# Moving the re-read residual rows from the hidden buffer to the turned-input buffer between two mixture-of-experts loops

## The chip, the cores and the metric

One core of a Trainium2 chip runs the whole program. The metric is the device time of one execution in microseconds (us). Before the change three runs took 798.75, 800.14 and 802.21 us, with a median of 800.14 us.

## What is computed

Everything is float32. A graph layer comes first, then a mixture of experts (MoE) that runs twice over the same weights:

```python
x = x + adj @ (layernorm(x) @ weight) + bias         # 1354 x 512
z = layernorm(x)
for _ in range(2):                                   # LOOPS
    zn = z * rsqrt(mean(z * z) + 1e-6) * norm_w
    combine = combine_weights(zn)     # 4 groups of 2 experts; the 2 best groups, 1 expert in each
    h = silu(einsum('td,efd->tef', zn, w1))          # 8 experts, 512 -> 1024
    y = einsum('tef,edf->ted', h, w2)                # 1024 -> 512
    z = z + einsum('ted,te->td', y, combine)
out = x + z
```

The kernel computes an expert only for the tokens that are routed to it.

## The kernel before

**Tiles.** The 1354 tokens are 11 tiles (`n_tiles`) of 128 rows. A float32 product is three TensorE products of fp32r parts (high by high, high by low, low by high), so each operand exists as a rounded "hi" part, written by ScalarE, and a "lo" part, written by VectorE. An expert `k` (0 to 7 in the first loop, 8 to 15 in the second) takes its first `M` = 3 tiles of tokens in order of token number: GpSimd gathers their rows from the rows in HBM (`zg`), VectorE scales them, TensorE turns them, and the turned hi and lo parts go to `xT`, in the SBUF tensor `area`. The hidden product runs over 8 blocks into PSUM; `silu` on ScalarE and `h_lo` on VectorE write the hidden values into `hT`. The second product gives three y tiles, t = 0, 1, 2, of 24 matmuls each. VectorE weights each (`take_y`, into `y_out`, which raises `s_yt`), and GpSimd adds its rows in HBM by an indirect accumulating DMA (`add`, into `zg[1]` in the first loop), which raises `s_add` by 16 when it has landed. An expert with more than 384 tokens has an overflow path that uses other parts of `area`. Tokens come in ascending order, so y tile t holds no token below number 128 t: z tile 0 can only be touched by y tile 0 of an expert, z tile 1 by y tiles 0 and 1.

**Between the loops.** Expert 7 is the last of the first loop. After its y tiles the new z is read back and routed anew:

- SP queue (lines 393 to 402): after the weight loads of experts 8 and 9 it waits until all 24 adds have landed, then loads the 11 z tiles into `z_in`, each with its own semaphore `s_zin[i]`; then it stores the reciprocal root mean squares (`rrms`) per group of tiles.
- TensorE (lines 838 to 862): it waits for the last `take_y`, runs 42 matmuls whose result nobody reads (`idle(42)`, 512 columns each, into the second y bank), and then for each tile i turns z tile i (`turn_z`, four transposes), runs `idle(2)` and computes the routing logits of tile i - 1 (`logits`, 8 small matmuls). Counts for routing (`running`, `running_all`) follow, then the turning of expert 8's inputs (`turn_x`).
- ScalarE (lines 652 to 686): four conversions of expert 8's second weights (`w2_hi`, which wait for the last y tile), then for each tile `copy_zT` (PSUM to SBUF, for the logits) and `square`, then the exponentials, then `x_hi` of expert 8 into `area`. Ahead of its first `silu` (expert 8, `k == E`) it waits for `s_zout`.
- GpSimd (lines 468 to 486): behind the last add into `zg[1]` it adds the old z, tile by tile, from `z_in` to the result `out` (`s_zout`), then waits for the stored `rrms` and gathers the rows of expert 8.
- VectorE: the lo parts of expert 8's second weights, then routing for each of four groups of up to three tiles.

`z_in` lives in `hT` (line 102). `hT` is read by the y products of expert 7, so no z tile can come in ahead of their end. The order on every queue is written out by hand.

Of the kernel before, what the change touches and what calls it, by code (L numbers as in the profile page):

```python
# [8 lines left out]
F32 = mybir.dt.float32  # L9
# [13 lines left out]
def adj_ffn_program(nc, N, x, adj_t, gnn_w, gnn_b, norm_w, w_route, w1, w2, out):  # L23
# [21 lines left out]
    with ExitStack() as ctx:  # L45
# [53 lines left out]
        xT = [area[:, h * KD * MT:(h + 1) * KD * MT].rearrange("p (k n) -> p k n", n=MT) for h in range(2)]  # L99
        xT_ov = [area[:, XO + h * KD * P:XO + (h + 1) * KD * P] for h in range(2)]  # L100
        hT_ov = [area[:, HO + h * KF * P:HO + (h + 1) * KF * P] for h in range(2)]
        z_in = hT_flat.bitcast(F32)
        hid_ov = zT[:].rearrange("p b n -> p (b n)")

        w_norm = sb("w_norm", [P, D], F32)
# [209 lines left out]
        @block.sync  # L315
        def _(sp):
            def load_x(i):
                if i >= XR:
                    sp.wait_ge(s_xn, i - XR + 1)
                sp.dma_start(x_raw[i % XR], x[i * P:(i + 1) * P, :]).then_inc(s_x[i % XR], 16)  # L320

            def load_adj(i):
                if i >= 2:
                    sp.wait_ge(s_adjl, i - 1)
                sp.dma_start(adj_raw[i % 2], adj_t[i]).then_inc(s_adj[i % 2], 16)

            def load_residual(i):
                b = i % 2
                if i < 2:
                    sp.wait_ge(s_xnT, n_tiles)  # L330
                else:
                    sp.wait_ge(s_sumst[b], 16 * (i // 2))
                sp.dma_start(half[:, b, :], x[i * P:(i + 1) * P, :]).then_inc(s_res[b], 16)

            def load_w1(k, c):
                sp.dma_start(part(raw1, c), w1[k % E, c]).then_inc(s_r1[c], 16)

            def load_w2(k, c):
                sp.dma_start(part(raw2, c), w2[k % E, c]).then_inc(s_r2[c], 16)

            def store_sum(i):
                sp.wait_ge(s_x1, i + 1)
                sp.dma_start(out[i * P:(i + 1) * P, :], half[:, i % 2, :]).then_inc(s_sumst[i % 2], 16)

            for i in range(XR):
                load_x(i)
                if i == 1:
                    for k in range(KD):
                        sp.dma_start(gw_raw[:, k * D:(k + 1) * D], gnn_w[k * P:(k + 1) * P, :]).then_inc(s_gw[k], 16)
            sp.wait_ge(s_made, 1)  # L350
            load_adj(0)
            load_adj(1)
            sp.dma_start(bias[:], gnn_b.partition_broadcast(P)).then_inc(s_const, 16)
            sp.dma_start(w_norm[:], norm_w.partition_broadcast(P)).then_inc(s_const, 16)
            sp.dma_start(wr[:], w_route.rearrange("k p n -> p k n")).then_inc(s_const, 16)
            sp.dma_start(norm_col[:], norm_w.rearrange("(k p) -> p k", p=P)).then_inc(s_const, 16)
            for i in range(XR, n_tiles):
                load_x(i)
            for rows in zg:
                for c in range(TOK, ROWS, P):  # L360
                    sp.dma_start(rows[c:c + P, :], xin[:, 0, :]).then_inc(s_padz, 16)
            sp.dma_start(out[TOK:, :], xin[:, 0, 0:D]).then_inc(s_padz, 16)
            for rows in wt:
                sp.dma_start(rows[TOK:, :].rearrange("(t p) e -> p t e", p=P),
                             xin[:, 0, 0:PADS * E].rearrange("p (t e) -> p t e", e=E)).then_inc(s_padz, 16)
            load_residual(0)
            load_residual(1)
            load_adj(2)
            sp.wait_ge(s_xn, n_tiles)
            sp.wait_ge(s_gwl, KD)  # L370
            for c in range(CH):
                load_w1(0, c)
            for i in range(n_tiles):
                if i + 3 < n_tiles:
                    load_adj(i + 3)
                b = i % 2
                sp.wait_ge(s_zrow, i + 1)
                for rows in zg:
                    sp.dma_start(rows[i * P:(i + 1) * P, :], zbuf[:, b, :]).then_inc(s_zst[b], 16)
                if i < n_tiles - 1:  # L380
                    store_sum(i)
                if i + 2 < n_tiles:
                    load_residual(i + 2)
                if i == n_tiles - 3:
                    for c in range(CH):
                        sp.wait_ge(s_w1l, c + 1)
                        load_w1(1, c)
                    sp.wait_ge(s_adjl, n_tiles)
                    for c in range(CH):
                        load_w2(0, c)  # L390

            for L in range(LOOPS):
                if L > 0:
                    sp.wait_ge(s_add, 16 * M * E)
                    for i in range(n_tiles):
                        sp.dma_start(z_in[:, i * D:(i + 1) * D], zg[L][i * P:(i + 1) * P, 0:D]
                                     ).then_inc(s_zin[i], 16)
                    for q, tiles in enumerate(groups):
                        sp.wait_ge(s_rr, q + 1)
                        for i in tiles:  # L400
                            n = n_tiles * L + i
                            sp.dma_start(zg[L][i * P:(i + 1) * P, D:D + 1], rrms[:, n:n + 1]).then_inc(s_rst, 16)
                sp.wait_ge(s_ct, NQ * (L + 1))
                sp.dma_start(ct[L], CT[:]).then_inc(s_ctst, 16)
                sp.wait_ge(s_ctst, 16 * (L + 1))
                sp.dma_start(total[:], ct[L][:, TOK - 1:TOK].rearrange("e o -> o e")).then_inc(s_tot, 16)

                def load_counts(e):
                    sp.dma_start(cb[:, e % 3, :], ct[L][e].partition_broadcast(P)).then_inc(s_cb[e % 3], 16)

                for t in range(M):
                    sp.wait_ge(s_xin[t], 16 * (E * L + 1))
                for e in (1, 0, 2):
                    load_counts(e)
                if L == 0:
                    store_sum(n_tiles - 1)
                sp.wait_ge(s_wts, L + 1)
                sp.dma_start(wt[L][0:TOK, :].rearrange("(i p) e -> p i e", p=P), wts[:]).then_inc(s_wst, 16)
                for e in range(E):
                    k = E * L + e  # L420
                    if k + 1 < E * LOOPS:
                        for c in range(CH):
                            sp.wait_ge(s_w2l, CH * k + c + 1)
                            load_w2(k + 1, c)
                    if 1 <= e and e + 2 < E:
                        sp.wait_ge(s_yt, M * (k - 1) + 1)
                        load_counts(e + 2)
                    if k + 2 < E * LOOPS:
                        for c in range(CH):
                            sp.wait_ge(s_w1l, CH * (k + 1) + c + 1)  # L430
                            load_w1(k + 2, c)

            for b in range(2):
                sp.wait_ge(s_zst[b], 32 * ((n_tiles + 1 - b) // 2))
                sp.wait_ge(s_sumst[b], 16 * ((n_tiles + 1 - b) // 2))
            sp.wait_ge(s_padz, 16 * (2 * PADS + 3))
            sp.wait_ge(s_wst, 16 * LOOPS)
            sp.wait_ge(s_rst, 16 * n_tiles)
            sp.wait_ge(s_add, 16 * M * E * LOOPS)
            sp.wait_ge(s_zout, 16 * n_tiles)  # L440
            sp.nop().then_inc(s_done, 1)

        @block.gpsimd
        def _(pool):
# [8 lines left out]
            def token(k, t):  # L453
                return idx[:, k % 3, t:t + 1]
# [13 lines left out]
            for L in range(LOOPS):  # L468
# [14 lines left out]
                for e in range(E):  # L483
# [49 lines left out]
                    for t in range(M):  # L533
                        pool.wait_ge(s_yt, M * k + t + 1)
                        if L == 0:
                            add(zg[1], token(k, t), y_out[:, t, :], s_add)
                        else:
                            pool.wait_ge(s_add, 16 * (M * k + t))
                            add(out, idx_out[:, k % 3, t:t + 1], y_out[:, t, 0:D], s_add)
# [4 lines left out]
        def _(act):  # L544
# [107 lines left out]
            for L in range(LOOPS):  # L652
# [17 lines left out]
                if L == 0:  # L670
                    w2_hi(first, CH - 1)
                ready(ACT.Silu, 2)
                for t in range(M):
                    x_hi(first, t)
                for e in range(E):
                    k = first + e
                    if e > 0:
                        w2_hi(k, 0)
                        w2_hi(k, 1)
                    if k == E:  # L680
                        act.wait_ge(s_zout, 16 * n_tiles)
                    for fb in range(KF):
                        silu(k, fb)
                        if e > 0 and fb < 2:
# [22 lines left out]
        def _(pe):  # L707
# [128 lines left out]
            for L in range(LOOPS):  # L836
                first = E * L
                if L > 0:
                    pe.wait_ge(s_yt, M * first)
                    pe.wait_ge(s_w1l, CH * (first + 1))  # L840
                    idle(42)
                    for i in range(n_tiles + 1):
                        n = n_tiles * L + i
                        if i < n_tiles:
                            turn_z(n)
                            idle(2)
# [519 lines left out]
```

## Time and profile before

| | |
|---|---|
| median of three runs | 800.14 us |
| the profiled execution | 800.44 us |
| its span in the profile | 798.6 us |
| TensorE matmul busy | 763.5 us (96%) |
| VectorE, ScalarE, GpSimd busy | 540.8 us (68%), 340.3 us (43%), 255.6 us (32%) |
| DMA | 136.28 MB, mean 171 GB/s |
| chain that ended last | TensorE 87%, VectorE 6%, DMA 3% |
| stretch between the loops | 448.0 us (last y matmul of expert 7) to 495.4 us (first hidden matmul of expert 8) |

Times in the trace are counted from the start of the span. Idle matmuls count as busy, so the busy share of TensorE says nothing of its useful work between the loops. The chain of waits is followed back from the last instruction, so what stands in it sets the end.

### The profile page before, as it was taken

The page shows a single profiled execution, that of the slowest core. Times are in us where ns is not written, and L with a number is a line of the kernel's source. Part 1 is how long each engine was busy: PE and PEld are TensorE (multiplying, and loading weights), DVE is VectorE, ACT ScalarE, POOL GpSimd, SP SyncE. Part 2 cuts the span into 40 slices and gives each one's busy share as a digit, 9 for nine tenths or more (in the row PEclk, how much of TensorE's full clock was granted, in tenths as well). Part 3 has the DMA queues.
Part 4 walks back from the last instruction along what each step waited for, and adds up shares of the span by engine and source line. Part 5 has one row for each costly group of instructions (what it writes and reads, how often), then busy time and mean ns, then how long its engine had stood idle before and what let it go on. Part 6 is the DMA issues. An engine that isn't in the chain of part 4 may idle for free.

```text
span 798.6 us, 11069 instructions
## 1 busy us (share of the span) xinstructions
PE 763.5 (96%) x3941; PEld 672.1 (84%) x3941; DVE 540.8 (68%) x1032; ACT 340.3 (43%) x590; POOL 255.6 (32%) x196
## 2 busy tenths in 40 slices
PE   5999999989999999999999998999999999999994
PEld 3678788769989899998989786998989888989893
DVE  6836766569687786867775347868677458677730
ACT  3424443344445464453646172544435334535430
POOL 0000000015552624426260271454362235262501
PEclk9999999999999999999999999999999999999997
DMA  6674554845766668676575694677666267765313
GB/s 245 140 237 153 205 178 156 305 147 171 194 210 164 186 181 193 224 182 176 140 184 167 155 215 112 181 179 230 175 174 163 76 165 233 176 184 137 76 15 39
DMA packets 56583, 136.28 MB, mean 171 GB/s; under 512 B 14448, under 2 KB 14448, under 8 KB 56512
## 3 DMA queue, kind: packets, MB, share of 16 engines
q1 hardware_dynamic: 40592, 102.27, 38.2%
q0 software_dynamic: 15920, 33.09, 22.8%
q8 instruction: 41, 0.67, 0.3%
q14 instruction: 30, 0.25, 0.1%
HBM read 108.40 MB, written 26.94 MB: 169 GB/s over the span
## 4 chain that ended last, share of the span: by engine, by line
PE 87%; DVE 6%; DMA 3%; issue 1%; ACT 1%; POOLq 0%; POOL 0%; DVEq 0%; SPq 0%; ACTq 0%
PE h_ps L877 11%; PE h_ps L879 11%; PE h_ps L878 11%; PE y_ps L918 10%; PE y_ps L917 10%; PE y_ps L916 10%; PE y_ps L715 4%; PE y_ps L717 4%; PE y_ps L716 4%; PE xt_ps L710 4%; PE y_ps L728 3%; PE h_ps L747 2%; DMA out<-y_ov,idx_out_ov 1%; DVE W L938 1%; DVE stats L941 1%
## 5 line engine op out<-in xcount | busy, mean ns | idle before, releaser
L877 PE MATMUL h_ps<-area,W 128*128 128x384 f32 x512 | 171.5, 335 | 1.9 <-DVE area L938 1.4
L446 POOL DMA_INDIRECT xin<-z_rows,idx x48 | 60.6, 1262 | 349.6 <-DVE idx L1000 170.8
L879 PE MATMUL h_ps<-area,W 128*128 128x384 f32 x512 | 171.2, 334 | 0.0
L878 PE MATMUL h_ps<-area,W 128*128 128x384 f32 x512 | 171.1, 334 | 0.0
L938 DVE TENSOR_TENSOR W<-raw,W 128x1024 fp32r<-128x1024 f32 (+1 forms) x132 | 156.9, 1203 | 13.3 <-ACT W L546 13.3
L546 ACT CAST W<-raw 128x1024 fp32r<-128x1024 f32 (+1 forms) x132 | 130.1, 1035 | 79.5 <-PE y_ps L918 78.8
L916 PE MATMUL y_ps<-W,hT 128*128 128x512 f32 x384 | 151.9, 395 | 0.0
L918 PE MATMUL y_ps<-W,hT 128*128 128x512 f32 x384 | 150.2, 391 | 0.0
L917 PE MATMUL y_ps<-W,hT 128*128 128x512 f32 x384 | 150.0, 391 | 0.0
L610 ACT ACTIVATE tmp<-h_ps 128x384 f32<-128x384 f32 x128 | 63.0, 492 | 117.6 <-PE h_ps L879 117.0
L938 DVE TENSOR_TENSOR hT<-tmp,hT 128x384 fp32r<-128x384 f32 x128 | 71.7, 560 | 56.8 <-ACT hT L611 56.2
L877 PEld LDWEIGHTS h_ps<-area,W 128*128 128x128 f32 x512 | 96.1, 188 | 3.8 <-DVE area L938 2.0
L878 PEld LDWEIGHTS h_ps<-area,W 128*128 128x128 f32 x512 | 96.1, 188 | 0.5
L879 PEld LDWEIGHTS h_ps<-area,W 128*128 128x128 f32 x512 | 96.1, 188 | 0.0
L918 PEld LDWEIGHTS y_ps<-W,hT 128*128 128x128 f32 x384 | 72.1, 188 | 15.3
L917 PEld LDWEIGHTS y_ps<-W,hT 128*128 128x128 f32 x384 | 72.2, 188 | 14.1
L916 PEld LDWEIGHTS y_ps<-W,hT 128*128 128x128 f32 x384 | 72.2, 188 | 13.9
L1199 DVE TENSOR_SCALAR y_out<-y_ps,wsel 128x512 f32<-128x512 f32 x48 | 35.8, 746 | 65.5 <-PE y_ps L918 65.5
L546 ACT CAST area<-xt_ps 128x512 fp32r<-128x512 f32 x50 | 28.0, 588 | 103.2 <-PE xt_ps L710 103.2
L1187 DVE TENSOR_SCALAR_CACHE_REDUCE junk<-cb,slot_f 128x1408 f16<-128x1408 f16 (+2 forms) x42 | 64.6, 1538 | 0.0
L446 POOL DMA_INDIRECT wsel<-combine,idx x48 | 59.8, 1246 | 14.6 <-issue 14.6
L450 POOL DMA_INDIRECT out<-y_out,idx_out x24 | 41.2, 1717 | 67.2 <-DMA out<-y_out,idx_out 31.9
(173 smaller groups left out, 1029.8 us busy)
## 6 DMA issues: line engine op xcount, KB each, us to landing
raw<-w SPq DMA_DIRECT2D x128, 512.0 KB, 5.0
raw<-adj_t SPq DMA_DIRECT2D x11, 704.0 KB, 4.3
z_rows<-zbuf SPq DMA_DIRECT2D x22, 256.5 KB, 3.5
cb<-counts SPq DMA_DIRECT2D x16, 352.0 KB, 5.2
raw<-x SPq DMA_DIRECT2D x11, 256.0 KB, 3.2
half<-x SPq DMA_DIRECT2D x11, 256.0 KB, 2.6
out<-half SPq DMA_DIRECT2D x11, 256.0 KB, 3.8
hT<-z_rows SPq DMA_DIRECT2D x11, 256.0 KB, 4.7
```

Source lines behind the costliest of these rows:

```text
L446: pool.indirect_dma_start(dst, None, rows, bass.IndirectOffsetOnAxis(ap=index, axis=0)).then_inc(ready, 16)
L450: pool.indirect_dma_start(rows, bass.IndirectOffsetOnAxis(ap=index, axis=0), src, None, compute_op=ALU.add).then_inc(ready, 16)
L546: act.copy(dst, src).then_inc(ready, 1)
L610: act.activation(tmp[:, fb % 2, :], h_ps[:, fb % 3, 0:MT], ACT.Silu)
L877: pe.matmul(dst, w1_part(0, kd, fb), xT[0][:, kd, :], start=(kd == 0), stop=False)
L878: pe.matmul(dst, w1_part(0, kd, fb), xT[1][:, kd, :], start=False, stop=False)
L879: mm = pe.matmul(dst, w1_part(1, kd, fb), xT[0][:, kd, :], start=False, stop=(kd == KD - 1))
L916: pe.matmul(dst, ah, w2_part(0, kf), start=(kf == 0), stop=False)
L917: pe.matmul(dst, ah, w2_part(1, kf), start=False, stop=False)
L918: mm = pe.matmul(dst, al, w2_part(0, kf), start=False, stop=(kf == KF - 1))
L938: dve.tensor_tensor(dst, src, hi.bitcast(F32), ALU.subtract).then_inc(ready, 1)
L1187: ins = dve.tensor_scalar(junk[:, t, t * P:], cb[:, k % E % 3, t * P:], slot_f[:, t:t + 1], float(t * P), ALU.is_le, ALU.add, accum_out=cn ...
```

## The change

The home of `z_in` moves from `hT` to the first 5632 columns of `area`, where the turned inputs of an expert lie. Each wait that guards a buffer moves with it.

```diff
-        z_in = hT_flat.bitcast(F32)
+        z_in = area[:, 0:SUP].bitcast(F32)
@@ SP queue, between the loops
                 if L > 0:
-                    sp.wait_ge(s_add, 16 * M * E)
+                    sp.wait_ge(s_h, KF * E)
                     for i in range(n_tiles):
+                        if i < M:
+                            sp.wait_ge(s_add, 16 * (M * (E - 1) + i + 1))
                         sp.dma_start(z_in[:, i * D:(i + 1) * D], zg[L][i * P:(i + 1) * P, 0:D]
                                      ).then_inc(s_zin[i], 16)
@@ GpSimd, the adds of an expert's y tiles
                         if L == 0:
+                            if e + 1 == E:
+                                pool.wait_ge(s_add, 16 * (M * k + t))
                             add(zg[1], token(k, t), y_out[:, t, :], s_add)
@@ ScalarE
                 ready(ACT.Silu, 2)
+                if L > 0:
+                    act.wait_ge(s_zout, 16 * n_tiles)
                 for t in range(M):
                     x_hi(first, t)
...
-                    if k == E:
-                        act.wait_ge(s_zout, 16 * n_tiles)
                     for fb in range(KF):
                         silu(k, fb)
@@ TensorE, between the loops
                     pe.wait_ge(s_yt, M * first)
                     pe.wait_ge(s_w1l, CH * (first + 1))
-                    idle(42)
                     for i in range(n_tiles + 1):
                         n = n_tiles * L + i
+                        if i == 2:
+                            idle(24)
                         if i < n_tiles:
                             turn_z(n)
                             idle(2)
```

So the loads of z wait for the hidden products of expert 7 (`s_h`) rather than for its y products; load 0 waits for the first add of expert 7, load 1 for the second, load 2 and all behind it for the third. On GpSimd each add of expert 7 waits until the one before it has landed. On TensorE `turn_z` of tiles 0 and 1 and `logits` of tile 0 come first, and 24 idle matmuls stand ahead of `turn_z` of tile 2.

## Rows read from the trace of the kernel before

**Rows 1.** The page: the span, and the chain that ended last by engine.
```profile
span 798.6 us, 11069 instructions
...
PE 87%; DVE 6%; DMA 3%; issue 1%; ACT 1%; POOLq 0%; POOL 0%; DVEq 0%; SPq 0%; ACTq 0%
```

**Rows 2.** The chain between the loops in order of time: start, length, what.
```profile
448.02 0.76 DVE y_out L1199
448.83 9.86 PE y_ps L728 x42
458.69 0.44 PE xt_ps L710 x4
459.13 0.47 PE y_ps L728 x2
459.59 0.44 PE y_ps L710 x4
...
460.50 0.79 PE h_ps L747 x8
461.29 0.49 PE xt_ps L710 x4
```

**Rows 3.** Timeline of GpSimd: start, length, instruction, idle time before and releaser.
```profile
439.08 1.56 POOL L450 DMA_INDIRECT z_rows<-y_out,idx  x1 [21.48 <-DVE y_out L1199]
443.61 1.55 POOL L450 DMA_INDIRECT z_rows<-y_out,idx  x1 [2.97 <-DVE y_out L1199]
449.05 1.55 POOL L450 DMA_INDIRECT z_rows<-y_out,idx  x1 [3.88 <-DVE y_out L1199]
457.74 1.55 POOL L450 DMA_INDIRECT out<-hT,every  x1 [7.14 <-DMA hT<-z_rows]
459.60 1.55 POOL L450 DMA_INDIRECT out<-hT,every  x1 [0.30 <-issue]
```

**Rows 4.** Line 450, windows at 439, 443 and 449 us: issue to landing.
```profile
DMA to landing us min/median/max: 5.5/5.5/5.5
...
DMA to landing us min/median/max: 4.9/4.9/4.9
...
DMA to landing us min/median/max: 5.1/5.1/5.1
```

**Rows 5.** Line 396, z loads: the eleven; landing of the first; landing of all.
```profile
L396 SPq DMA_DIRECT2D hT<-z_rows x11: 327/432/655, 454.2 to 459.1; - x11
...
DMA to landing us min/median/max: 2.7/2.7/2.7
...
DMA to landing us min/median/max: 2.7/4.7/8.8
```

**Rows 6.** Timeline of ScalarE from the last y tile of expert 7 on.
```profile
448.07 3.89 ACT L546 CAST W<-raw 128x1024 fp32r<-128x1024 f32 x4 [10.23 <-PE y_ps L918]
459.16 0.59 ACT L576 COPY zT<-xt_ps 128x512 f32<-128x512 f32 x1 [7.20 <-PE xt_ps L710]
```

**Rows 7.** TensorE by stretches, first loop: us, PE busy, granted clock, DMA; timeline row.
```profile
165.00:166.00 1.00, 0.00 (x0) 1.00 0.69 230
168.00:169.00 1.00, 0.81 (x4) 0.89 0.56 197
172.00:173.00 1.00, 1.00 (x6) 0.90 0.41 161
...
167.33 0.66 PE L710 MATMUL xt_ps<-ident,xin 128*128 128x128 f32 x4 [2.59 <-DVE xin L1165]
```

**Rows 8.** The same between the loops; then a row of the chain.
```profile
483.00:484.00 1.00, 0.96 (x4) 0.50 0.05 0
...
483.54 3.19 PE y_ps L728 x8
```

**Rows 9.** The last add into the result; first conversion into area for expert 8.
```profile
476.36 1.55 POOL L450 DMA_INDIRECT out<-hT,every  x1 [0.30 <-issue]
...
491.75 0.57 ACT L546 CAST area<-xt_ps 128x512 fp32r<-128x512 f32 x1
```

## The prediction, made before the changed kernel ran

> **What bounds the kernel now.** I read the page first: TensorE carries 87% of the chain that ended last in a span of 798.6 us [rows 1]. So a change counts only where TensorE's own order gets shorter, or where something that it waits for comes sooner. The change touches only the stretch between the loops, so next I read the chain of waits there [rows 2]. The reader should see that nothing in it is a DMA: the last y tile is taken at 448.02 (0.76 us), 42 idle matmuls run from 448.83 for 9.86 us, and z tile 0 is turned at 458.69 without a wait. z tile 2 is turned at 461.29. That is the mark by which I measure the change. Behind it both kernels do the same work on TensorE, so what tile 2 gains or loses there goes to the end, unless a later wait takes it.
>
> The idle matmuls cover a chain of DMAs. The third add of expert 7 starts at 449.05 [rows 3] and lands 5.1 us later, at 454.15 [rows 4]. The first z load is issued at 454.2 and lands after 2.7 us, at 456.9 [rows 5]; GpSimd, which waits for it too, goes on at 457.74 [rows 3]. So the idle matmuls end 1.0 to 1.8 us after z tile 0 is there. One idle matmul is 9.86 / 42 = 0.235 us.
>
> **The change, part by part.**
>
> *TensorE's own work.* 42 - 24 = 18 idle matmuls go, 18 x 0.235 = 4.2 us. The work ahead of tile 2 is only moved: turning tile 0 (0.44), two idle (0.47), turning tile 1 (0.44), two idle (0.47) and logits of tile 0 (0.79) are 2.6 us on either side of the change [rows 2]. If nothing were waited for, tile 2 would be turned at 448.83 + 2.6 + 24 x 0.235 = 457.1, a gain of 4.2 us. Three waits stand against that.
>
> *The chained adds, and tile 1.* Of expert 7 the first add starts at 439.08 and lands after 5.5 us, at 444.6 [rows 3, 4]. The second starts at 443.61 now. With the new wait it starts at about 444.9 (landing, and the 0.3 us that GpSimd takes between two DMAs [rows 3]). It lands 4.9 us later, at 449.8. Nothing waits behind it on GpSimd but the third add. Only now may SP issue load 1; at 2.7 us it is there at 452.5 to 452.6. Load 0 goes out at 444.6 and lands at 447.3, before TensorE asks. So TensorE turns tile 0 at 448.83, ends its two idle matmuls at 449.7, and then waits for tile 1 until 452.6: a new wait of 2.9 us that the kernel before does not have. It could be less by 0.3 if GpSimd goes on at once, or more by up to 2 us if load 1 takes the median 4.7 us instead of 2.7 [rows 5]; I take 2.7, since it runs beside one indirect DMA and not beside ten loads.
>
> *ScalarE's copy.* Its four conversions end at 448.07 + 3.89 = 451.96, and copying tile 0 takes 0.59 [rows 6], so logits of tile 0 could start at 452.55 at the earliest. Tile 1 ends later (452.6 + 0.44 + 0.47 = 453.5), so this wait is hidden. If tile 1 came in time it would be the bound.
>
> *To tile 2.* 453.5 + 0.79 = 454.3, and 24 x 0.235 = 5.6 us of idle matmuls: 459.9 at full clock. Against 461.29 that is a gain of 1.35 us.
>
> *The third add and load 2.* The third add would start at 449.05 and now waits for the second: 449.8 + 0.3 = 450.1, 1.05 us later. Landing at 455.2, load 2 issued at once and there at 457.9 at 2.7 us, 459.9 at 4.7 us. Both ends are within the idle matmuls, so this costs nothing; it begins to cost when load 2 takes longer than about 4.7 us. Loads 3 to 10 are issued about 1 us later than before. TensorE takes a tile each 1.7 us (459.59 to 461.29 [rows 2]) and loads are issued 0.49 us apart (4.9 us for ten gaps [rows 5]), so they gain on it, and I take no cost for them.
>
> *The clock.* A pause of TensorE has a second price. In the first loop it sat idle for 2.59 us until 167.33; the granted clock then fell to 0.50 for 0.22 + 3 + 0.2 = 3.4 us (0.89 in the stretch from 168 and 0.90 in that from 172, three stretches at 0.50 between) [rows 7]. Between the loops there is a second such drop, around 483, after a pause of 1.3 us behind small matmuls; 8 idle matmuls that would take 1.88 us took 3.19 [rows 8]. 0.50 is 1.2 of 2.4 GHz. In the changed kernel TensorE is idle from 448.0 to 448.8 and from 449.7 to 452.6, more than in either case. I expect a drop. Of 3.4 us at half clock up to 1.7 us is lost, if all of it falls into matmuls, and about 1.0 if it begins 1.4 us ahead of the end of the pause. The rows at hand have one that began 1.4 us after work went on and one that began just ahead of it, so I take 1.5. If there is no drop, it costs nothing. Tile 2 is then turned at 459.9 + 1.5 = 461.4, 0.1 us later than now.
>
> *The moved wait on ScalarE.* `x_hi` now waits for all adds to `out`. The last starts at 476.36 now, and `x_hi` first runs at 491.75 [rows 9]. Even at 8.8 us to landing (the longest of the z loads [rows 5]) it is done at 485.2, 6.6 us ahead. In the changed kernel the adds of tiles 0 and 1 go out ahead of tile 2, so the last comes sooner still. Cost: nothing. If that cover were gone, each us late would go straight into the start of expert 8, with `x_hi` and TensorE's wait for its first inputs queued behind.
>
> *SP.* The wait for the hidden products costs nothing: they all end ahead of the first y tile, and so ahead of the first add, for which load 0 waits anyway. The weight loads of experts 8 and 9 stand ahead of the z loads in either kernel.
>
> **The sum.** The profiled execution took 800.44 us, 1.8 us over its span, and 0.3 above the median. Change at tile 2: -4.2 (idle matmuls) + 2.9 (tile 1) + 1.5 (clock), with rounding +0.1 to +0.2. I forecast 800.3 us by the median, no change that can be measured. Its own range, by 0.3 to 0.5 us either way, is 799.6 to 801.0.
>
> **The rivals.**
>
> *A. The pause doesn't lower the clock.* For it: TensorE does transposes and two idle matmuls in the middle of the pause, and 24 idle matmuls follow. Against it: both drops of the trace follow shorter pauses [rows 7, 8]. Time: 461.29 - 459.9 = 1.35 us less, 798.8 us.
>
> *B. The chained adds don't hold tile 1 up.* If the first add lands by 443.6 and the second as it does now or sooner, tile 1 would be there near 451. Then ScalarE's copy bounds: logits at 452.55, 453.35, plus 5.6 gives 459.0, a gain of 2.3 us, 797.8. If the idle matmuls too were not the bound, load 2 would be: 457.9, a gain of 3.4 us, 796.8. Against it: the first add took 5.5 us [rows 4].
>
> *C. Slower: load 2 is late.* Now two adds into `out` go out at 451.9 and 453.8, right behind the third add, and are under way while it and load 2 are. In the kernel before the first z load had none beside it, and the last of the eleven, which had, took 8.8 us against 2.7 [rows 5]. The point from which it decides is a landing of load 2 later than the mark, 461.3 - 455.2 = 6.1 us after issue. At 8.8 us it lands at 464.0, 2.7 us behind the mark: 802.9 us. Against it: most of the load beside those 8.8 us was the other ten z loads. The Trainium skill (DMA: Bandwidth & Descriptors, section Issuing engines are not separate DMA queues) says that DMAs of SP and GpSimd run on the same 16 engines and interleave. By that rule the early adds to `out` can't be free for load 2. Rival C is what the rule would do here. The longer landings of the later loads agree with it.
>
> *D. The change does not do what it says*, in that tile 1 comes no sooner than before it could be used: it is nearly my forecast, since with the clock the moved work buys only what the pause loses; its chance is within that of the forecast.
>
> **How the numbers follow.** Forecast (tile 1 late, clock drops) 0.45, A 0.25, B 0.12, C 0.12, what I don't see 0.06. The three runs of before differ by 3.5 us, so I allow about 0.8 us for the medians beyond the cases. The range from 797.3 to 802.8 reaches into B and takes in most of C. About 4 us (0.5%) is what a measurement of this kernel can tell from no change. To be faster by that, B with its idle matmuls out of the way and the second drop of the clock (1.3 us) gone is needed: 0.07. To be slower by it, C together with a full drop of the clock is needed: 0.05. Within 0.5%: 0.88.
>
> **What would show it.** In the chain of the changed kernel: a wait of TensorE near 449.7 to 452.6 for a DMA, with the second add of expert 7 starting at 444.9 (behind a DMA, not behind VectorE) and the third at 450.1. The granted clock at 0.50 for some 3.4 us soon after, with the 24 idle matmuls at 7 us rather than 5.6. Tile 2 turned near 461.4 without a wait. The wait for `s_zout` not in the list of waits. I am wrong if tile 1 is turned by 450, if the clock stays at 1.00, or if tile 2 waits for its load.

## The result and the profile after

The changed kernel took 803.75 us (median of 5 runs, 802.36 to 804.24) against 800.14 us before. The ratio is 1.0037, with a 95% interval of 1.0022 to 1.0053: 1.8 to 4.2 us slower. The forecast was no change, with a range up to 802.8 us. Some executions fall into a slower state, so ratios here and below compare fast runs alone, which leaves out two of the ten runs of e11 (815.28 and 816.23 us).

The page of the changed kernel: its span, TensorE's row of part 1, the clock in 40 slices, and the chain by engine.

```profile
span 801.8 us, 11038 instructions
...
PE 762.4 (95%) x3923; PEld 670.8 (84%) x3923; DVE 541.3 (68%) x1032; ACT 340.2 (42%) x590; POOL 254.5 (32%) x196
...
PEclk9999999999999999999999799999999999999997
...
PE 84%; DVE 6%; DMA 5%; issue 2%; ACT 1%; POOL 0%; SPq 0%; POOLq 0%; ACTq 0%; DVEq 0%
```

Against [rows 1] the span grew by 3.2 us, TensorE fell from 87% to 84% of the chain and DMA rose from 3% to 5%. One slice of the clock, the 23rd, shows 7. The chain between the loops (start, length, what) says where it is:

```profile
439.30 5.57 DMA z_rows<-y_out,idx
...
445.61 4.89 DMA z_rows<-y_out,idx
...
450.52 2.62 DMA area<-z_rows
...
453.19 1.11 PE y_ps L716 x4
454.30 0.85 PE y_ps L734 x2
455.15 1.51 PE h_ps L753 x8
456.67 8.29 PE y_ps L734 x24
464.96 0.44 PE xt_ps L716 x4
```

Where [rows 2] has VectorE's last take and 42 idle matmuls, the chain now runs through the first add of expert 7, the second, and the load of z tile 1. Then come four turnings in 1.11 us that take 0.44 at full clock, and 24 idle matmuls in 8.29 us (0.345 each; 0.235 before). Tile 2 is turned at 464.96, where before it was 461.29. Everything ahead of the stretch lies 0.2 us later in this profile, so the change costs 3.45 us here. The first hidden matmul of expert 8 starts at 498.87 instead of 495.43, 3.2 us later by the same measure, which is the difference of the spans.

GpSimd's timeline, beside [rows 3]:

```profile
439.30 1.56 POOL L454 DMA_INDIRECT z_rows<-y_out,idx  x1 [21.48 <-DVE y_out L1206]
445.61 1.55 POOL L454 DMA_INDIRECT z_rows<-y_out,idx  x1 [4.75 <-DMA z_rows<-y_out,idx]
451.24 1.93 POOL L454 DMA_INDIRECT z_rows<-y_out,idx  x1 [4.07 <-DMA z_rows<-y_out,idx]
453.47 1.96 POOL L454 DMA_INDIRECT out<-area,every  x1 [0.30 <-issue]
455.74 1.55 POOL L454 DMA_INDIRECT out<-area,every  x1 [0.30 <-issue]
462.77 1.57 POOL L454 DMA_INDIRECT out<-area,every  x1 [5.48 <-DMA area<-z_rows]
```

The second and third adds wait for a DMA and no longer for VectorE. Two adds into the result follow the third at once. The granted clock by stretches (us, TensorE busy, clock, DMA share, GB/s):

```profile
452.00:453.00 1.00, 0.00 (x0) 0.53 0.50 186
...
461.00:462.00 1.00, 1.00 (x4) 0.50 1.05 346
462.00:463.00 1.00, 1.00 (x5) 0.85 1.08 416
```

Between these rows it is 0.50 throughout. It fell at 452.06, in the pause, and came back at 462.3: 10.2 us at 1.2 GHz instead of 2.4. In all five runs the mean clock of the execution was 0.985 to 0.988, and in the runs of the kernel before that the experiments are compared with 0.987 to 0.996. The drops that the forecast went by lasted 3.4 us [rows 7, 8]. Load 2, its issue and its time to landing:

```profile
L400 SPq DMA_DIRECT2D area<-z_rows x1: 320/320/320, 457.0 to 457.0; - x1
DMA to landing us min/median/max: 5.3/5.3/5.3
```

It landed at 462.3, 5.3 us after issue, where the first z load before took 2.7 [rows 5]. So behind the slow idle matmuls stood a second bound, at which tile 2 would have been 1 us late even with the clock up.

### The profile page after: what moved, and what is told of

Same layout as the page of the kernel before. It is cut to its first block, busy times and chain, and to the rows that moved or that the text cites. A ratio compares the mean times of both kernels' runs of the same rounds, so it can differ in the third digit from the quotient of the medians.

```text
span 801.8 us, 11038 instructions
## 1 busy us (share of the span) xinstructions
PE 762.4 (95%) x3923; PEld 670.8 (84%) x3923; DVE 541.3 (68%) x1032; ACT 340.2 (42%) x590; POOL 254.5 (32%) x196
## 4 chain that ended last, share of the span: by engine, by line
PE 84%; DVE 6%; DMA 5%; issue 2%; ACT 1%; POOL 0%; SPq 0%; POOLq 0%; ACTq 0%; DVEq 0%
PE h_ps L884 11%; PE h_ps L886 11%; PE h_ps L885 11%; PE y_ps L925 9%; PE y_ps L924 9%; PE y_ps L923 9%; PE y_ps L721 4%; PE y_ps L723 4%; PE y_ps L722 4%; PE xt_ps L716 4%; PE y_ps L734 2%; PE h_ps L753 2%; DMA z_rows<-y_out,idx 1%; DMA out<-y_ov,idx_out_ov 1%; DVE W L945 1%
```

## The experiments

All are compared with runs of the kernel before on the same chip. "Tile 2" and "expert 8" are the start of turning z tile 2 and of the first hidden matmul of expert 8, in us after VectorE had taken the last y tile (the start of TensorE's first work behind it), from the profiled run by its timeline. (In e9 TensorE waited 1.0 us longer, for z tile 0; there the count starts 0.06 us behind the end of the take, where its work would have begun.) Such an offset leaves out what differs in the rest of the span, but it comes from one run. The totals vary by some 3 us from run to run, in some kernels by 5.

| kernel | tile 2 | expert 8 | clock low between the loops, us | ratio to before (95%) |
|---|---|---|---|---|
| before | 12.3 | 46.6 | 3.4, around 483 | |
| changed | 15.75 | 49.8 | 10.2 | 1.0037 (1.0022 to 1.0053) |
| e4 home only | 12.3 | 46.4 | none | 1.0005 (0.9996 to 1.0015) |
| e5 chained adds only | 12.75 | 47.2 | 3.4, around 482 | 1.0023 (1.0007 to 1.0038) |
| e1 busy | 13.1 | 47.4 | 3.4, around 487 | 1.0015 (1.0004 to 1.0027) |
| e2 hold | 14.8 | 48.9 | 6.8 | 1.0044 (1.0027 to 1.0060) |
| e3 busy and hold | 10.2 | 46.0 | 3.4, around 491 | 1.0014 (1.0002 to 1.0027) |
| e8 no idle matmuls | 13.2 | 60.2 | 37 | 1.0116 (1.0097 to 1.0135) |
| e11 half filled | 15.7 | 49.8 | 6.8 | 1.0024 (1.0009 to 1.0038) |
| e12 idle matmuls first | 14.4 | 49.1 | 6.8, and again at 483 | 1.0031 (1.0017 to 1.0045) |
| e6 own semaphores | 15.0 | 49.1 | 10.2 | 1.0008 (0.9990 to 1.0025) |
| e7 own, busy, hold | 8.8 | 44.4 | 3.4, around 482 | 0.9985 (0.9969 to 1.0000) |
| e9 as e7, last adds behind | 9.25 | 43.3 | none | 0.9967 (0.9950 to 0.9983) |
| e10 home, last adds behind | 12.3 | 46.25 | none | 0.9998 (0.9987 to 1.0009) |

The first theory: the pause for tile 1 lowers the clock, and that is the loss. Its rival: the early adds into the result hold up load 2. The first two kernels take one away each, the third both.

**e1, TensorE kept busy.**

```diff
                     for i in range(n_tiles + 1):
+                        if i == 1:
+                            idle(14)
                         if i == 2:
-                            idle(24)
+                            idle(30)
```

> The changed kernel with TensorE kept busy: 14 idle matmuls ahead of turning z tile 1, and 30 in place of 24 ahead of tile 2. Clock theory: the 3.0 us pause for tile 1 lowers the granted clock, and that is what turns the gain into a loss. Then there is no drop here between 452 and 462, and tile 2 is no longer bound by idle matmuls at half clock. But load 2 landed only at 462.3 in the changed kernel (5.3 us after issue), so tile 2 should be turned at about 462.4, 2.5 us sooner than the 465.0 of the changed kernel and still 0.9 later than before: about 801.2 us. If only the clock mattered and load 2 could come in 2.7 us, tile 2 would be turned at about 462.0 by its idle matmuls, without a wait. If the pause is not the cause, the clock falls here too and tile 2 is turned past 465.

TensorE's timeline in e1:

```profile
450.30 3.89 PE L734 MATMUL y_ps<-W 128*128 128x512 f32 x16
454.30 0.66 PE L716 MATMUL y_ps<-ident,area 128*128 128x128 f32 x4
...
456.07 7.09 PE L734 MATMUL y_ps<-W 128*128 128x512 f32 x30
463.01 0.66 PE L716 MATMUL xt_ps<-ident,area 128*128 128x128 f32 x4
```

There is no wait for a z tile, and the clock is at 1.00 in every stretch of 1 us from 450 to 465. Two of these stretches, one in what was the pause and one in the second block of idle matmuls:

```profile
452.00:453.00 1.00, 1.00 (x6) 1.00 0.51 53
...
460.00:461.00 1.00, 1.00 (x6) 1.00 0.82 145
```

The mean clock was 0.991 to 0.996 in the ten runs of e1, above every run of the changed kernel. Thirty idle matmuls took less time (7.09 us) than the 24 of the changed kernel did. Tile 2 came 2.6 us sooner than in the changed kernel, the total 800.77 us against 799.42 of before. Load 2, issued at 457.8, took 5.2 us and landed at 463.0, when tile 2 was turned. The clock was the larger part of the loss. Tile 2 is still 0.8 us later than before. The 30 idle matmuls end just when load 2 lands, so either could set that; e2 and e3 take the late load away. The total is 0.15% over before (0.04 to 0.27%).

**e2, the adds into the result held until load 2 is there.**

```diff
+                    pool.wait_ge(s_zin[2], 16)
                     for i in range(n_tiles):
                         pool.wait_ge(s_zin[i], 16)
                         add(out, ...)
```

> The changed kernel, but GpSimd waits for load 2 ahead of the first add into the result, so that no add into the result is under way beside the third add of expert 7 and load 2. Contention theory: those early adds delay the third add (5.7 us against 5.1) and load 2 (5.3 against 2.7). Then the third add takes about 5.1 us and load 2 about 2.7, and load 2 lands at about 459.2 instead of 462.3. Clock theory: the pause stays, so the drop stays, and tile 2 is turned at 465.0 as in the changed kernel: no gain in the total, 803 to 804 us. If load 2 was the bound, the total falls by up to 3 us.

Load 2 in e2, and the turning of tile 2:

```profile
L400 SPq DMA_DIRECT2D area<-z_rows x1: 319/319/319, 457.1 to 457.1; - x1
...
DMA to landing us min/median/max: 2.7/2.7/2.7
...
464.27 0.60 PE L717 MATMUL xt_ps<-ident,area 128*128 128x128 f32 x4
```

The load is back at 2.7 us and the third add took 5.3 instead of 5.7, so the early adds did hold both. It landed 4.4 us before TensorE asked. The total, 802.90 us, is still 0.44% over before. The offset of tile 2 fell by 0.9 us, since the drop of the clock was shorter in this run (6.8 us). Its mean clock was 0.992, in the other three runs of e2 0.987 to 0.989, so the clock of one kernel is not low equally long in all its runs.

**e3, both, with 14 and 18 idle matmuls.**

> Both edits: 14 idle matmuls ahead of tile 1, 18 ahead of tile 2, and GpSimd waits for load 2 ahead of the adds into the result. If the clock and the contention together make up the loss, tile 2 is turned at about 459.2 to 459.5, 2.1 us sooner than before the change (461.5 on the same scale), and the total is about 798 us. If the contention is not the early adds, load 2 stays at 462.3 and the total at 801.

Tile 2 came when expected, 2.1 us sooner than before the change. The total did not: 800.61 us against 799.42. The first hidden matmul of expert 8 came only 0.6 us sooner. The chain in e3 shows where the rest of the 2 us went:

```profile
481.04 0.09 DVE rrms L1246
...
481.14 0.32 SPq L406
...
481.50 3.02 DMA z_rows<-rrms
...
484.78 3.32 DMA xin<-z_rows,idx
```

The gather for expert 8 waits for the last store of `rrms`. Before, that store was issued at about 483.1, 7 us behind the last add into the result (476.36 [rows 9]), and the gather started 2.3 us after the last counting matmuls (483.04). In e3 the last add started at 478.54 and the store was issued at 481.1, into its traffic, and took 3.0 us; the gather came 3.7 us after the counting. TensorE then waited 2.4 us for its first inputs, and the one drop of its clock between the loops came behind that, at 489.9. The adds run at GpSimd's pace, 1.86 us each, from load 2 on. An earlier tile 2 moves the rest forward, but not them: held until load 2 is there, they start at 459.93 in e3, 2.2 us later than before (457.74). That the total is 0.14% over before (0.02 to 0.27%) although expert 8 starts sooner in the profiled run stays unexplained.

**e4 and e5, one part of the change alone.** e4 has the new home and the wait ahead of `x_hi`, and nothing else. e5 is the kernel before with this:

```diff
                         if L == 0:
+                            if e + 1 == E:
+                                pool.wait_ge(s_add, 16 * (M * k + t))
                             add(zg[1], token(k, t), y_out[:, t, :], s_add)
```

> The kernel before with z_in in area and the wait for s_zout ahead of x_hi, and nothing else: one wait for all adds, unchained adds, 42 idle matmuls. All theories: the home by itself costs nothing, 800.1 us, tile 2 turned at 461.3 to 461.5, no wait of ScalarE for the adds into the result. Rival: the new home or the earlier wait costs part of the 3.6 us; then it is slower than 801.

> The kernel before with one line of the change alone: each add of expert 7 waits until the one before it has landed. Chain theory: the first add of expert 7 takes 5.5 to 6.0 us to land, so the second starts at about 445.6 instead of 443.6 and the third at about 451.2 instead of 449.1, 2.1 us later. The 42 idle matmuls end 1.0 to 1.8 us after z tile 0 is there today, so TensorE waits for it by 0.3 to 1.1 us and the total grows by that: about 800.1 us beside 799.4 of before. Rival: the chain costs nothing since the idle matmuls cover it; then the third add starts at 449.1 as now.

The home costs nothing that can be told (799.78 against 799.42 us). The chain moved the third add from 449.05 to 450.96, and TensorE waited 0.2 us for z tile 0 behind its 42 idle matmuls, tile 2 coming 0.45 us later: 801.76 against 801.05 us, by the ratio 0.23% slower (0.07 to 0.38%). It is small in the profiled run, as the idle matmuls cover most of it.

**e6, own semaphores and no chain.** Each of the last three adds raises a semaphore of its own, for which SP waits, so no add waits for the one before. The other waits on `s_add` count three adds fewer.

```diff
-                            add(zg[1], token(k, t), y_out[:, t, :], s_add)
+                            add(zg[1], token(k, t), y_out[:, t, :], s_last[t] if k == E - 1 else s_add)
...
-                            sp.wait_ge(s_add, 16 * (M * (E - 1) + i + 1))
+                            sp.wait_ge(s_last[i], 16)
```

> The changed kernel with a semaphore of its own for each of the three last adds, and no chain of waits between them. Chain theory: the second add starts at 443.8 and lands at 448.7, load 1 is there at 451.4 instead of 453.2, and the pause ahead of tile 1 is about 1.4 us instead of 3.0. The third add starts at 449.3 instead of 451.2 and load 2 is there at about 460 instead of 462.3. If the length of the pause sets the length of the drop of the clock, tile 2 is turned at 460 to 461.5, up to 4 us sooner than in the changed kernel, 799.5 to 801 us. If any pause gives the same drop of 10 us, tile 2 is turned at 463 and the total is 802.

The second add started at 443.57, but beside load 0 it took 5.8 us, so the pause was 2.2 us and not 1.4. The clock was low from 451.2 to 461.5, as long as in the changed kernel, and tile 2 came 2.7 us later than before. So removing the chain does not mend this run. Over ten runs e6 is level with before all the same (802.09 against 801.05 us, 0.10% faster to 0.25% slower). Their mean clocks spread from 0.985 to 0.994, where the changed kernel has 0.985 to 0.988. Whether the shorter pause spares some runs part of the drop is not shown, as only one has a profile.

**e7, own semaphores, 8 and 16 idle matmuls, adds held.**

> All three mends: own semaphores in place of the chain, 8 idle matmuls ahead of tile 1 and 16 ahead of tile 2 (in place of 24), and the adds into the result held until load 2 is there. Load 2 should land at about 457.1 and tile 2 be turned at about 457.6, 3.7 us sooner than before the change. Rival, from the kernel with 14 and 18 idle matmuls: the adds into the result start no sooner than before the change (457.7) and run at 1.86 us each, so the last store of rrms lands behind them and the gather for expert 8 starts by their end: then the first hidden matmul of expert 8 gains no more than 2 us and the total no more than that, 797.5 to 799 us; if TensorE's pause for that gather lowers the clock again, nothing is left of the gain.

Tile 2 came 3.5 us sooner than before the change, the first hidden matmul of expert 8 2.2 us sooner, the total 0.15% lower (0 to 0.31%). The rival in the expectation is what happened: GpSimd waits 4.8 us for the store of `rrms` ahead of the gather.

```profile
POOL xin L451 <- DMA z_rows<-rrms: 4.8, 1, 4.8
```

**e8, no idle matmuls ahead of tile 2.**

```diff
-                        if i == 2:
-                            idle(24)
```

> The changed kernel without the 24 idle matmuls ahead of tile 2: TensorE waits for load 2 instead. In the changed kernel they took 8.3 us at half clock and ended 2.5 us after load 2 was there. Clock theory: load 2 lands at about 462.3 and tile 2 is turned there, 2.5 us sooner, but at half clock, which the pause of 7 us makes last: the turning and logits behind it take longer until the clock is back, so of the 2.5 us some 1 to 2 are lost again: 802 to 803.5 us. If the idle matmuls were needed to bring the clock back, it stays at half through several z tiles and the total is over 804.

The first forecast, 802 to 803.5 us, missed by far; the second case, that the idle matmuls are needed to bring the clock back, is what happened: 810.52 us, 1.2% over before. TensorE's timeline and clock in e8:

```profile
462.23 1.11 PE L716 MATMUL xt_ps<-ident,area 128*128 128x128 f32 x4 [5.89 <-DMA area<-z_rows]
...
462.00:472.00 10.00, 9.77 (x42) 0.50 1.06 269
472.00:482.00 10.00, 10.00 (x42) 0.50 1.06 144
482.00:490.00 8.00, 8.00 (x35) 0.50 0.07 7
490.00:492.00 2.00, 2.00 (x15) 0.80 0.00 0
```

Tile 2 was turned when load 2 landed, as expected. But the clock, down since 453.7, then stayed at 0.50 until 490.8, through all z tiles but the last, though TensorE counts as busy for nearly all of it. Per tile it does four transposes, two idle matmuls and eight logits matmuls with 12 columns. The clock came back at 490.8, behind a stretch that had the six counting matmuls of the second group and then a turning and two idle matmuls in it; the same stretch of the first group had not brought it back. In the changed kernel the same tiles run at 1.00, because the clock had come back during the 24 idle matmuls ahead of them. They are not only cover for the DMAs. (Without them TensorE also pauses a second time, 5.9 us ahead of tile 2; the runs don't part the two.)

**e11, half of the pause filled.** `idle(7)` ahead of tile 1.

> The changed kernel with 7 idle matmuls ahead of tile 1, which fill half of the pause of 3.0 us; 24 ahead of tile 2 as in the changed kernel. If a pause of 1.4 us is short enough, the clock stays up, and load 2, landing at about 462.3, is the bound: tile 2 turned at 462.4, a total of about +1 us to before. If it lowers the clock all the same, tile 2 is turned at 464 or later as in the changed kernel, +3 us.

Inconclusive as a dose: the first add of expert 7 took 6.6 us to land in the profiled run, so the pause was 2.4 us and not 1.4. The clock fell at 455.5 for 6.8 us, and tile 2 came as late as in the changed kernel. So filler sized for one landing time of the add does not fill the pause when the add lands later.

**e12, the idle matmuls first.** The changed kernel with its 24 idle matmuls directly behind the turning of tile 1, ahead of the logits.

```diff
-                        if i == 2:
-                            idle(24)
                         if i < n_tiles:
                             turn_z(n)
-                            idle(2)
+                            idle(26 if i == 1 else 2)
```

> The changed kernel with its 24 idle matmuls directly behind the turning of tile 1, ahead of the logits of tile 0 instead of behind them: the same pause for tile 1 and the same work up to tile 2, in another order. In the changed kernel the clock fell at 452.1, TensorE went on at 453.2 with turning and logits until 456.7, and the clock came back at 462.3, 5.6 us into the 24 idle matmuls. Theory: what runs behind the pause decides how long the drop lasts; the sparse logits prolong it. Then here the clock is back by 459 and tile 2, which load 2 (462.3) bounds again, is turned at about 462.5 to 463, 2 us sooner than in the changed kernel, total about 802. Rival: the drop has a length that the pause sets; then it ends at 462.3 here too, tile 2 at 464.9, total as the changed kernel.

TensorE's timeline and clock in e12:

```profile
453.05 1.12 PE L716 MATMUL y_ps<-ident,area 128*128 128x128 f32 x4 [3.54 <-DMA area<-z_rows]
453.81 8.36 PE L734 MATMUL y_ps<-W 128*128 128x512 f32 x26
462.82 0.64 PE L716 MATMUL xt_ps<-ident,area 128*128 128x128 f32 x4
...
451.00:452.00 1.00, 0.00 (x0) 0.80 0.55 66
458.00:459.00 1.00, 1.00 (x5) 0.79 1.13 121
```

The pause was even longer (3.5 us), yet the clock was back at 458.4, 4.6 us after the idle matmuls began, and tile 2 came 1.3 us sooner by its offset. In the changed kernel they began at 456.67 and it was back 5.6 us later. The length of the drop, 6.8 us, settles nothing, as e2 and e11 had it too with the old order. Counted from the start of TensorE's work behind the pause, the clock was back after 5.4 us in e12 and after 7.1 to 9.4 in the four runs with the logits first (e2, e11, changed, e6). That fits the theory, with one profiled run each. The profiled run had a second drop at 482.3, as long again, and the total gained only about 0.5 us on the changed kernel (0.31% over before instead of 0.37%, intervals that overlap); the mean clock of its ten runs was 0.985 to 0.990, hardly above that of the changed kernel.

**e9 and e10, the last adds behind the gathers.** GpSimd issues the adds of z tiles 8 to 10 into the result, with a semaphore of their own, behind the three gathers for expert 8. e9 is e7 with this, e10 is e4 with it.

```diff
-                    for i in range(n_tiles):
+                    for i in range(n_tiles - 3):
                         pool.wait_ge(s_zin[i], 16)
                         add(out, every[:, i:i + 1], z_in[:, i * D:(i + 1) * D], s_zout)
...
                     gather(xin[:, t, :], zg[L], token(first, t), s_xin[t])
+                if L > 0:
+                    for i in range(n_tiles - 3, n_tiles):
+                        pool.wait_ge(s_zin[i], 16)
+                        add(out, every[:, i:i + 1], z_in[:, i * D:(i + 1) * D], s_ztail)
```

> The kernel with own semaphores, 8 and 16 idle matmuls and the held adds, and in addition the last three adds into the result (z tiles 8 to 10) issued behind the gathers for expert 8 instead of ahead of them. In the kernel without this edit the last store of rrms landed behind those adds, and the gather started 3.8 us after the counting matmuls of the last group (483.5 after 479.7) where before the change it was 2.3 us (485.3 after 483.0). If the train of adds is what held it, it should be about 2.3 us again: gather at 482.0, first hidden matmul of expert 8 at about 492.0, 3.5 us sooner than before the change, total 3 to 3.5 us less than before (0.4%). If the gather is held by something else, it stays at 483.5 and the total as without the edit, 0.15% under before.

> The kernel before with z_in in area and the last three adds into the result behind the gathers, nothing early: the control for the last edit. In the kernel before, the last of those adds starts at 476.4 and the gather at 485.3, 2.3 us behind the counting matmuls, so the adds hold nothing: no change against before, within 0.1%. If the train held the gather there too, this gains 0.5 to 1 us by itself.

GpSimd's timeline in e9:

```profile
471.63 1.56 POOL L458 DMA_INDIRECT out<-area,every  x1 [0.30 <-issue]
482.87 1.01 POOL L454 DMA_INDIRECT xin<-z_rows,idx  x1 [9.67 <-DVE idx L1014]
484.19 0.98 POOL L454 DMA_INDIRECT xin<-z_rows,idx  x1 [0.30 <-issue]
485.47 0.95 POOL L454 DMA_INDIRECT xin<-z_rows,idx  x1 [0.31 <-issue]
486.73 2.11 POOL L458 DMA_INDIRECT out<-area,every  x1 [0.30 <-issue]
```

The gather waits for VectorE's indices and no longer for the store, and starts 2.2 us after the counting matmuls (480.67). The clock stays at 1.00 between the loops, also behind the wait of 1.8 us for z tile 0. e9 took 797.48 us against 800.53: 0.33% faster than before (0.2 to 0.5%), and by the ratios 0.7% faster than the changed kernel. The expectation was 0.4%. The intervals of e7 and e9 overlap, so by the totals alone the last edit's share is not settled; by the profiled runs expert 8 starts 1.1 us sooner than in e7. e10 shows no gain from the edit by itself, so the gain is that of the early tiles, once what stands behind them can follow.

## Why the prediction was wrong

- **The new wait for tile 1** held. Forecast: the second add behind the first's landing, TensorE waiting from 449.7 to 452.6. Measured: a wait of 3.0 us until 453.19. It was 0.4 us later than forecast, most of it GpSimd's 0.7 us from landing to start where I took 0.3. e5 shows the later adds alone.
- **The clock is the step that failed, by its size.** "I expect a drop" was right; "I take 1.5" was not. From 453.19 to 464.96 TensorE did work that takes 0.44 + 0.47 + 0.79 + 5.63 = 7.3 us at full clock in 11.8 us. The term was 4.4 us. With the 0.4 above that is the 3.3 us between the forecast for tile 2 (12.6 us after the last take) and the measured 15.9. I took the length of a drop as a constant from two rows, both of which had idle matmuls behind them soon. e8 shows that the length depends on what follows (37 us without the 24 idle matmuls, though with a second pause); e12 fits that but does not settle it, and why the changed kernel had 10.2 us and e2 6.8 stays open. e1, without the pause, had no drop and lost 2.6 of the 3.45 us less.
- **Load 2 at 2.7 us and "costs nothing"** was wrong in the term and right in the sum, by chance. The load took 5.3 us; the slow idle matmuls hid it. Rival C had its mechanism (adds into the result on the same DMA engines), shown by e2 with 2.7 us. Its price was less than the 2.7 us I gave it: with the clock up (e1) tile 2 is 0.8 us late. The Trainium skill (DMA: Bandwidth & Descriptors, section Issuing engines are not separate DMA queues) says that DMAs started by SP and GpSimd run on the same 16 engines and interleave. The runs agree: load 2 took 5.3 us beside the two adds, 2.7 without.
- **ScalarE's copy, SP's wait, `x_hi`'s wait and the home** held: none of them is among the waits that matter, and e4 is level with before. One reading under it did not: the last add into the result started at 477.67 and not sooner than the 476.36 of before, since the adds from tile 2 on waited for load 2. `x_hi` first ran at 494.43, so the cover was there all the same.
- **Rival A** (no drop) was priced at 798.8 us. It would have been no gain: load 2 lands at 462.3 in the changed kernel, where the idle matmuls at full clock would have ended at 453.2 + 7.3 = 460.5 and tile 2 of the kernel before, shifted by the 0.2 us, was turned at 461.5. e1 agrees (tile 2 0.8 us later than before). **Rival B** needed the second add unchained, and e6 shows 2.2 us of pause even then.
- **"What tile 2 gains or loses goes to the end"** held for a loss. For a gain it does not: e3 gained 2.1 us at tile 2 and 0.6 at expert 8, since the adds into the result and the store of `rrms` came next. The forecast didn't need that step, but a forecast of a gain would have been wrong by it. A slip of arithmetic changes nothing: 0.3 to 0.5 us around 800.3 is 799.8 to 800.8 at most, not 799.6 to 801.0.
- **The second drop**, around 483 before [rows 8], is absent in the changed kernel, where the 8 idle matmuls took 2.08 us instead of 3.19. It gave nothing back: from the last counting matmuls to expert 8 it is 12.2 us against 12.4, since the gather sets that stretch.

## What to carry to other kernels

Where a change trades filler matmuls for an earlier start, work out the waits that it opens ahead of the filler, and price the clock by what TensorE does behind the pause, not by the length of an earlier drop: here dense filler brought it back, and a pattern of transposes, two idle matmuls and small ones did not for 28 us. A transfer that is started early also starts what hangs on it (here two accumulating adds), right beside the transfer that is critical; hold it back until that has landed. And when one bound is moved, look at the trains of transfers with a fixed pace that don't move with it: three mends together gave 0.15% until the last adds were put behind the gather, and 0.33% then (the intervals overlap).

## What the runs showed of the hardware

- The granted clock was low for 3.4, 6.8, 10.2 and 37 us in the runs of this case, behind pauses of 1.3 to 3.5 us. Sorted by what followed: transposes with groups of three to five idle matmuls between them, 3.4 (before, in the first loop); 26 idle matmuls behind four transposes, 6.8 (e12); turning and logits first and then 24 idle matmuls, 6.8 (e2, e11) and 10.2 (changed, e6); turning and logits only, 37 (e8, with a second pause of 5.9 us ahead of tile 2). Where 24 or 26 idle matmuls followed, the clock was back 4.1 to 6.0 us after they began. Whether the length of the pause or its place has a part of its own stays open: e2 and the changed kernel differ by 3.4 us in the drop with pauses of 3.2 and 3.0 us. Not every pause brought a drop: the clock stayed at 1.00 behind 1.8 us ahead of tile 0 in e9, and behind 1.3 us ahead of the last counting matmuls in the changed kernel.
- A TensorE that the profile shows as busy does not always have its full clock: in e8 it was busy for 27.8 of the 28 us from 462 to 490, at 0.50 throughout, while in the changed kernel the same repeated work ran at 1.00, having begun there. The Trainium skill (TensorE: Matmul & The Clock Gate, section What's actually happening) says that the throttled state is the default and that activity releases it. In e8 a busy share of nearly 1 by the profile did not release it for 28 us.
- One 256 KB load of z took 2.5 to 2.7 us with no add into the result under way (loads 0 and 1 of the changed kernel, load 2 in e2 and e3), and 5.0 to 5.5 as load 2 beside two of them (changed, e1, e6, e8). Load 0 took 3.3 to 4.7 us where an add of expert 7 had been issued ahead of it (e6, e7, e9). An add of expert 7 took 4.7 to 7.0 us from issue to landing.
